# Two one-hot builders of an edge sort, made four columns at a time by one broadcast compare of two tensors

### What is the reference?

```python
def _L0_gnn_ref(x, edge_src, edge_dst, w, W1, W2, W3):          # 3125 nodes, 50000 edges, D = 256
    agg = jax.ops.segment_sum(x[edge_dst], edge_src, num_segments=N_NODES)
    y = agg + w * x
    h = relu(y @ W1.T); h = relu(h @ W2.T); h = relu(h @ W3.T)   # 256 -> 64 -> 32 -> 256
    return h + x

x = x + _L0_gnn_ref(layernorm(x), src, dst, ...)
x = x + ffn(layernorm(x))                                       # 8 experts, top 2, gelu, hidden 1024
```

### What was edited?

The low one-hots of four columns of the sort, and the lane one-hots of four pairs, are each made by one `tensor_tensor` over 512 elements instead of four `tensor_scalar` over 128. One operand repeats an iota four times, the other repeats each fp32 index 128 times. The wait for a free slot is for all four at once, `hot_ok` goes up by 4, and the ring of lane one-hots has 12 slots instead of 14 (a multiple of 4); `paths` keeps its place.

```diff
-HOT_RING = 14
+HOT_RING = 12
+BATCH = 4
...
             def permute(c, j):
                 at, cols = sorts[c], COLS[c]
                 n, slot, one = FIRST_TILE[c] + j, j % PERM_RING, slice(j, j + 1)
-                if j >= PERM_RING:
-
-                    dve.wait_ge(S["perm_done"], n + 1 - PERM_RING)
+                if j % BATCH == 0:
+                    if j >= PERM_RING:
+
+                        dve.wait_ge(S["perm_done"], n + BATCH - PERM_RING)
+                    dve.tensor_tensor(at["low"][:, slot:slot + BATCH], bcast(iota0[:, :], BATCH),
+                                      bcast_in(at["low_f"][:, j:j + BATCH], P), ALU.is_equal)
                 high = at["high"][:, slot]
-                dve.tensor_scalar(at["low"][:, slot], iota0[:, :], at["low_f"][:, one], None, ALU.is_equal)
...
-            def one_hot(c, i):
+            def one_hots(c, i):
                 n = FIRST_PAIR[c] + i
                 if n >= HOT_RING:
 
-                    dve.wait_ge(S["pair_done"], n + 1 - HOT_RING)
-                dve.tensor_scalar(hot[:, n % HOT_RING, :], iota1[:, :], lanes[:, n:n + 1], None,
-                                  ALU.is_equal).then_inc(S["hot_ok"], 1)
+                    dve.wait_ge(S["pair_done"], n + BATCH - HOT_RING)
+                dve.tensor_tensor(hot[:, n % HOT_RING:n % HOT_RING + BATCH, :], bcast(iota1[:, :], BATCH),
+                                  bcast_in(lanes[:, n:n + BATCH], P), ALU.is_equal).then_inc(S["hot_ok"], BATCH)
...
-                    one_hot(c, i)
+                    if i % BATCH == 0:
+                        one_hots(c, i)
```

More of the change, by code:

```diff
@@ L66, in gnn_moe @@
                           for n in range(2))
-        paths = shared[0:1, (Z_SLOTS + HOT_RING + 2) * P // 2:].bitcast(i32).rearrange("o (w h i) -> o w h i", w=2, h=2)
+        paths = shared[0:1, (Z_SLOTS + HOT_RING + 4) * P // 2:].bitcast(i32).rearrange("o (w h i) -> o w h i", w=2, h=2)
         agg_sb = shared[:, 0:ROWS]
```

### Where does the old version spend its time?

The page is one execution under the profiler, slowest core; times in us unless marked ns, Lnnn a source line. Parts: engine busy times, 40 slices in busy tenths (PEclk is TensorE's granted clock), DMA queues, the critical chain, the costliest instruction groups (busy, mean ns, idle before and its releaser), DMA issues.

```text
span 1141.1 us, 18194 instructions
## 1 busy us (share of the span) xinstructions
PE 720.2 (63%) x4227; PEld 433.8 (38%) x4228; DVE 730.6 (64%) x2390; ACT 233.3 (20%) x338; POOL 607.8 (53%) x674
## 2 busy tenths in 40 slices
PE   8635266446522464332222477469999999999992
PEld 5512122112101121010000256347767777777762
DVE  6999999999935999344333287835445454545441
ACT  2100000000000000001111554013333334343331
POOL 1064874577778777777777110524444444444441
PEclk7655555555555555555555588789999999999996
DMA  4111111111111111123222125212222222222224
GB/s 139 42 28 34 37 35 26 37 43 43 53 44 40 43 42 53 45 71 101 82 77 77 33 93 194 92 56 37 46 37 41 41 41 41 40 43 37 45 33 126
DMA packets 48526, 64.69 MB, mean 57 GB/s; under 512 B 14865, under 2 KB 31910, under 8 KB 48166
## 3 DMA queue, kind: packets, MB, share of 16 engines
q0 software_dynamic: 23296, 27.56, 12.5%
q1 hardware_dynamic: 24902, 36.26, 9.6%
q10 hardware_dynamic: 288, 0.40, 0.1%
HBM read 49.21 MB, written 18.17 MB: 59 GB/s over the span
## 4 chain that ended last, share of the span: by engine, by line
PE 36%; DVE 29%; POOL 19%; issue 10%; DMA 2%; SPq 1%; ACT 1%; ACTq 0%; POOLq 0%; DVEq 0%
POOL shared L394 18%; DVE w_lo L574 6%; DVE w_lo L572 6%; PE ps L1127 5%; PE ps L1129 4%; PE ps L1128 4%; PE ps L1107 4%; PE ps L1108 4%; PE ps L1109 4%; PE ps L1116 4%; DVE w_lo L571 4%; DVE shared L590 3%; PE ps L1095 1%; DMA shared<-z_table,dst_i 1%; DVE w_lo L533 1%
## 5 line engine op out<-in xcount | busy, mean ns | idle before, releaser
L394 POOL DMA_INDIRECT shared<-z_table,dst_i x392 | 412.7, 1053 | 213.0 <-issue 129.7
L976 PE MATMUL ps<-shared 128*128 128x128 f16 x512 | 132.9, 286 | 233.9 <-DMA shared<-z_table,dst_i 163.6
L590 DVE TENSOR_SCALAR shared<-iota,lanes 128x128 f16<-128x128 f16 x512 | 122.7, 264 | 128.7 <-PE ps L976 128.2
L961 PE MATMUL ps<-w_lo 128*128 128x232 f16 (+2 forms) x392 | 135.0, 361 | 68.8 <-DVE w_lo L574 58.7
L976 PEld LDWEIGHTS ps<-shared 128*128 x512 | 53.2, 104 | 328.8 <-issue 319.7
L443 POOL DMA_INDIRECT total<-lanes,dest_slot x56 | 89.8, 1604 | 127.4 <-ACT lanes L901 124.1
L850 ACT ACTIVATE w_hi<-stage 128x512 f32 x64 | 40.2, 629 | 561.1 <-DMA stage<-in_weights 533.0
L792 DVE SCALAR_TENSOR_TENSOR xs<-ps,xs 128x1024 f16<-128x1024 f32 x56 | 68.6, 1225 | 95.5 <-ACT xs L896 95.5
L574 DVE TENSOR_SCALAR w_lo<-iota,w_lo 128x128 f16<-128x128 f16 (+2 forms) x392 | 125.3, 320 | 0.0
L1127 PE MATMUL ps<-w_hi,xs 128*128 x448 | 123.4, 275 | 2.9 <-DVE xs L792 2.9
L1128 PE MATMUL ps<-w_hi,xs 128*128 x448 | 122.9, 274 | 0.0
(11 more groups left out here) (204 smaller groups left out, 1007.1 us busy)
## 6 DMA issues: line engine op xcount, KB each, us to landing
stage<-in_weights SPq DMA_DIRECT2D x64, 256.0 KB, 2.6
shared<-z_table,dst_i POOLq DMA_INDIRECT x392, 2.4
shared<-in_b SPq DMA_DIRECT2D x1, 4096.0 KB, 12.0
total<-xs SPq DMA_DIRECT2D x5, 640.0 KB, 3.3
x_table<-shared SPq DMA_DIRECT2D x5, 640.0 KB, 4.5
out<-total SPq DMA_DIRECT2D x1, 3125.0 KB, 11.7
xs<-in_x SPq DMA_DIRECT2D x4, 640.0 KB, 7.6
xs<-in_b SPq DMA_DIRECT2D x1, 1024.0 KB, 4.3
```

What stands on the lines that cost most here:

```text
L394: pool.indirect_dma_start(out=z_ring[:, t * P:(t + 1) * P], out_offset=None, in_=z_table, in_offset=bass.IndirectOffsetOnAxis(ap=dst_i[:, ...
L590: dve.tensor_scalar(hot[:, n % HOT_RING, :], iota1[:, :], lanes[:, n:n + 1], None, ALU.is_equal).then_inc(S["hot_ok"], 1)
L961: pe.matmul(ps_perm[:, 0:cols + PAIRS[c]], at["low"][:, j % PERM_RING], at["high"][:, j % PERM_RING], start=j == 0, stop=j == cols - 1).th ...
L976: pe.matmul(ps_agg[:, bass.ds(block, P)], z_ring[:, bass.ds(tile, P)], hot[:, n % HOT_RING, :], start=False, stop=False, skip_group_check= ...
```

### How long did it take before?

| what | value |
|---|---|
| time, median of 3 runs (lowest to highest) | 1142.93 us (1142.75 to 1144.82) |
| the profiled execution: its time, its span | 1142.8 us, 1141.1 us |
| VectorE busy, whole span | 730.6 us (64%) |
| GpSimd busy, whole span | 607.8 us (53%) |
| chain that ended last: gathers of L394 | 18% of the span |
| L394, 392 gathers: shortest, median, longest | 940, 944, 5246 ns |
| L394, first and last start | 63.3 us, 629.8 us |
| L571 (low one-hot), 392: busy, mean | 99.8 us, 255 ns |
| L590 (lane one-hot), 512: busy, mean | 122.7 us, 264 ns |
| gathers in the stretch 260 to 282 us, VectorE busy 22.00 of 22 us | 16 |
| gathers in the stretch 540 to 560 us, VectorE busy 6.46 of 20 us | 17 by the count, one start each 1.25 us |

### Did it help?

The edit cost 3.8% of the run time.

The kernel went from 1142.84 us (median of 4 runs, 1141.69 to 1144.82) to 1186.80 us (median of 4, 1183.22 to 1190.33): 44.0 us slower, a ratio of 1.0383, 95% interval 1.0338 to 1.0427. The profiled execution after took 1183.57 us, so it is one at the low end; its span is 1181.8 us against 1141.1 us, 40.7 us more.

A forecast was written before the change was run, and what follows sets the result against it. Up to 210.86 us VectorE was taken to bound the kernel, from there the gathers to 629.8 us. 1142.9 - 3.5 + 26 gave about 1165 us, 8 in 10 between 1137 and 1195.

The forecast's parts named there:

- 26 us lost: Third and fourth sorts: 90 batches on GpSimd's path delay gathers; 58 us at 0.65 us each, taken as 26 us.
- the reason given: Beside GpSimd's gathers: two-tensor operations of VectorE stretch them, and what delays a gather delays the end; 26 us lost.
- the gain ahead of the third sort: Up to 210.86 us, bound by VectorE: 70 low and lane batches save 0.05 us each, 3.5 us earlier.
- the last sort: Last sort's gathers: VectorE is busy for only 6.46 of 20 us, so no effect was expected.
- the row that it used: Kernel before, profile: a broadcast compare stretched a gather from 0.94 to 3.07 us, read as until the compare was over.
- The damping that was named: Third and fourth sorts: slowed gathers delay TensorE's permutes, VectorE idles, gathers beside it keep to 1.25 us; under half of 58 us.

The follow-up runs named there:

- the lane compares alone: Against the changed kernel: low one-hots again by four single compares, lane one-hots still by one broadcast compare, waits and ring kept; 1163.75 us.
- the low compares alone: Against the changed kernel: lane one-hots again by four single compares, low one-hots still by one broadcast compare, waits and ring kept; 1157.57 us.

### Why was the prediction right about the direction, and short by half of the size?

The forecast was 1165 us, from 3.5 us gained and 26 us lost; the change took 1186.8 us. The direction held for the reason given, and three terms of the sum were wrong or missing: the gain ahead of the third sort, the last sort, and the stretch after the last gather.

**The main cause.** A broadcast compare over 512 elements with both operands in SBUF keeps a gather of GpSimd from finishing until about a whole gather's time after the compare is over: of the 71 gathers that took over 1.3 us instead of 0.94, 60 end 0.89 to 0.96 us after the end of a 512-element two-tensor operation. All gathers together grew from 412.7 to 481.8 us, and the last one started 37.9 us later. With the index operand of the same compares moved to PSUM (and the sums of the last block of nodes left out), the kernel took 1138.35 us, 0.9986 of the time before (interval 0.9961 to 1.0011), and of 161 gathers that met only such compares 157 took 0.97 us or less. The Trainium skill, in "SBUF — State Buffer", section "Who interferes with whom", has the rule that a VectorE instruction with two SBUF inputs contends with a GpSimd instruction that reads SBUF, and one with at most one SBUF input, outside the two-port modes, does not; these gathers read their row numbers from SBUF, and the two runs agree with the rule (means of 1229 and 1039 ns). The same section infers that a `tensor_tensor` should leave descriptor generation alone; these indirect gathers, which also read their row numbers, took 2.05 and 2.65 us beside such operations instead of 0.94 us. Which part of a gather is held, no run shows. The forecast had read a gather as stretched until the operation is over; in the row that it used, a gather of 3.07 us beside an operation of 2.87 us, the gather ended 0.81 us after it (221.81 against 221.00 us).

**That VectorE gains 3.5 us ahead of the third sort.** The saving itself was sized rightly: one compare saves about 0.05 us over four that start 0.163 us apart, and with the operand in PSUM the third sort's gathers started at 207.40 us, 3.5 us before the 210.86 us of the kernel before. The step that failed was to treat this part as bound by VectorE and the gathers there as slack. The second sort's gathers stretched from 72.1 to 102.4 us, which used up the 23.0 us that GpSimd had waited, and the third sort's gathers started 5.9 us later instead of 3.5 earlier: 9.4 us of the miss.

**That some 90 compares in the busy parts of the third and fourth sorts cost 26 us.** Measured 13.1 + 13.4 = 26.5 us, or 0.29 us for each of the 90, well under the 0.65 us that the low halves of the weights cost each. The damping that was named is in the trace: VectorE now waited 29.3 us for TensorE's permutes ahead of its low compares, before it had waited 0.0 ahead of the low one-hots. But the forecast went from 58 us (90 compares at 0.65 us) to 26 us by a choice that was not worked out, so that it came out within 0.5 us is in part luck.

**That the last sort is not touched.** Its gathers took 135.2 us instead of 129.8. No broadcast compare is needed for that: with four single compares under the change's waits they took 136.8 us. There the low halves of the weights no longer begin in the middle of a gather; 23 of 29 are running when one begins (in the kernel before 3 of 30, in the change 15 of 29), and such a gather took 1.28 us in the median. The waits alone do not decide it, either: under the same waits, with the compares' index operand in PSUM, it was 6 of 29, and these gathers took 130.0 us. The step that failed was to ask only what the compares hold off, and not where the low halves would fall after the change. What sets where they fall, and what the lane compares add in this sort, stays open.

**What was left out.** From the last gather to the first step behind the weights takes 3.3 us more (7.86 to 11.13 us). This comes with the waits for four and the smaller ring, not with the two-tensor compares: it takes 11.24 us with single compares under the same waits, and 12.12 us with the operand in PSUM. By the traces, VectorE's longest wait for TensorE's pairs in this stretch grew from 1.55 to 5.11 us, and the last low halves stand behind that wait in VectorE's order; no run took this out alone. In the profiled execution, at 1183.57 us, the four misses (9.4, 0.5, 5.4 and 3.3 us) add up to the 18.6 us above the forecast. With single compares under the change's waits and ring the whole kernel took 1151.49 us, a ratio of 1.0100 (1.0076 to 1.0124) to the kernel before, so about 11 of the 44 us come without any broadcast compare, and the rest needs them.

### What carries over to other kernels?

Before small VectorE operations are merged into a two-tensor one, look at how far apart they start, not at how long each lasts (264 ns long, 163 ns apart), and look for GpSimd beside them: a two-tensor operation with both operands in SBUF can cost a gather of GpSimd more than its own length (one compare of 0.60 us made a gather of 0.94 us take 2.05 us), and with one operand in PSUM it cost next to nothing (157 of 161 gathers took 0.97 us or less). An engine's idle time ahead of a hand-over is a budget. Of the 23.02 us that GpSimd waited ahead of the third sort, the lane compares alone left 16.87 and the low compares alone 13.94; both together used all of it and more.

### What did the runs show of the hardware that was not expected?

A held gather does not resume where it stood. A gather that was 0.50 us old when a compare began still needed 0.95 us after the compare's end, though a whole gather takes 0.94 us. The Trainium skill, in "SBUF — State Buffer", section "A bandwidth-pool intuition that's wrong (but worth ruling out)", reports a DMA issued by GpSimd beside a `tensor_copy` of VectorE as blocked until the end of VectorE's operation plus about 115 ns. Here, beside two-tensor operations, 60 of the 71 gathers longer than 1.3 us ended 0.89 to 0.96 us after that end, so that each of these collisions cost most of a gather anew.

Not every meeting is a collision. In the last sort of the kernel before, beside a VectorE with little to do, a gather that was 0.51 us old when a two-tensor operation of 512 elements began still took only 0.94 us. A busy VectorE alone does not hold a gather: in the kernel before, 150 gathers ran beside a VectorE that was busy for more than 95% of their time and had no two-tensor operation in it, and they took 0.98 us in the mean and 1.23 us at most. What makes a gather that is already under way go through or start over stays open.
